# A four-stage conditional block on one core: re-ordered prologue, LoRA splits at the head of a step, last neighbour sums on TensorE

### What does this kernel compute?

```python
# x: [8, 512, 256] float32; per batch element: a mask type, a category, an expert, three scalars
def L0(x):                       # masked softmax pooling; score depends on the column l alone
    s = tanh(x @ W1 + b1) @ v
    p = softmax(where(mask[type], s[:, None, :], -1e30))   # l <= j, l >= j or l != j
    return (p @ x) / mask.sum(-1)[..., None]
def L1(x): return x @ W[cat] + b[cat]
def L2(x):                       # F = 1024 hidden features, 16 common and 16 expert LoRA ranks
    h = relu(x @ wi.T + 2 * lora(x, common_wi) + 2 * lora(x, expert_wi))
    return h @ wo.T + 2 * lora(h, common_wo) + 2 * lora(h, expert_wo)
def L3(y):                       # reflecting second differences along features and tokens
    return zX * lap_features(y) + zY * lap_tokens(y) + zR * y * (1 - y)
x = x + L0(x); x = x + L1(x); x = x + L2(x); out = x + L3(x)
```

### Which lines change?

The loads of the prologue are re-ordered, and the small ones go to ScalarE's queue. TensorE's prologue has more warm-up matmuls; logits(0) takes the fp32 row maxima with an fp32 selector instead of three bf16 parts, and projections 1 to 3 stand later. The expert's LoRA factors for b + 2 are loaded in the middle of step b, and their first split (round_lora and split_lora of n, 0) stands near the head of the step. The second maxima are scanned during step 0, from a copy in SBUF, and parted into bf16 by POOL. The last element's neighbour sums are matmuls with a scaled neighbour matrix (neighbours_last), fp32, in place of transfers and some vector operations. fold_bank puts the first two folds of element 0 into the rb banks, and split_x1 works in two halves. The first matmul of logits(n) for n < 2 and the final sums are shown in part.

```diff
-            sp.dma_start(b1v[:, :], b1v_d).then_inc(s["ld_w1"], 16)
-            sp.dma_start(ids[:, :], ids_d).then_inc(s["ld_ids"], 16)
             load_xn(0, 0)
-            load_xT(2)
-            load_xT(3)
             sp.wait_ge(s["ld_ids"], 16)
             load_mask(0)
-            load_xT(4)
-            load_xT(5)
-            load_wc(0, 0)
             for raw, common_d in ((la_raw, la_common_d), (lb_raw, lb_common_d)):
                 sp.dma_start(raw[0:4 * RC, :], common_d).then_inc(s["ld_common"], 16)
             load_lora(0)
+            load_xT(2)
+            load_xT(3)
+            load_wc(0, 0)
             sp.dma_start(wi[:, :, :], wi_d).then_inc(s["ld_wi"], 16)
+            sp.dma_start(wo[:, :, :], wo_d).then_inc(s["ld_wo"], 16)
+            load_xT(4)
+            load_xT(5)
             load_xT(6)
+            load_xn(1, 1)
             load_xT(7)
-            sp.dma_start(wo[:, :, :], wo_d).then_inc(s["ld_wo"], 16)
             for b in range(1, B):
                 load_mask(b)
-            load_xn(1, 1)
+
+            sp.dma_start(nbr[:, :, :], nbr_d).then_inc(s["ld_nbr"], 16)
...
-            def step(b, l3=True, xn_left=True):
+            def step(b, l3=True, left=True):
                 slot = b & 1
-                load_lora(b + 1)
                 if l3:
                     shift(b - 1)
                 load_wc(b + 1, 1 - slot)
-                if xn_left:
+                if left:
+                    load_lora(b + 2)
                     load_xn(b + 2, slot)
                 if l3:
                     store(b - 1)
 
+            load_lora(1)
             step(0, l3=False)
...
+                    if n == 0:
+                        pe.wait_ge(s["rowmax_done"], 1)
+                        pe.wait_ge(s["sel_f_done"], 4)
+                        pe.wait_ge(s["diag_first"], 16)
+                    else:
+                        pe.wait_ge(s["diag_rest"], 16 * (B - 1))
+                    pe.matmul(xb[1][:, :], sel_f[:, n, :], rowmax[0][:, 0:S], start=True, stop=False)
...
+            def neighbours_last():
+
+                pe.wait_ge(s["nbr_done"], 1)
+                for c in (1, 0):
+                    pe.wait_ge(s["end_x3"], 2 - c)
+                    mm = pe.matmul(tb_[:, c, :], nbr_end[:, c, :], x3[:, 1 - c, :], start=True, stop=c == 0)
+                mm.then_inc(s["end_near"], 1)
+                for to, at in ((slice(1, S), slice(0, S - 1)), (slice(0, S - 1), slice(1, S)), (slice(0, 1), slice(1, 2)),
+                               (slice(S - 1, S), slice(S - 2, S - 1))):
+                    mm = pe.matmul(tb_[:, 1, to], nbr_end[:, C, :], x3[:, 1, at], start=False, stop=to.start == S - 1)
...
-            keep_warm(12)
-            pe.wait_ge(s["ld_w1"], 32)
+            keep_warm(18)
+            pe.wait_ge(s["ld_w1"], 16)
             project(0)
+            keep_warm(3)
             score_rows(0)
             score(0)
+            keep_warm(12)
+            logits(0)
+            spread_blocks()
+            spread_rows()
+            carry_sums(0, 0)
             project(1)
-            spread_maxima(0)
-            project(2)
-            carry_sums(0, 0)
-            logits(0)
-            score(1)
             pool_block(0, 0)
             pool_block(0, 1)
-            project(3)
+            score(1)
+            fold(0, FOLDS[0])
             pool_block(0, 2)
             pool_block(0, 3)
-            score(2)
+            fold(0, FOLDS[1])
             for j in range(J):
                 turn(0, j)
-            score(3)
-            score_rows(1)
-            fold(0, FOLDS[0])
-            fold(0, FOLDS[1])
+            project(2)
             layer1(0)
             fold(0, FOLDS[2])
             fold(0, FOLDS[3])
+            score(2)
+            project(3)
...
             tanh(0)
             split_h(0)
-            tanh(1)
             act.wait_ge(s["ld_cf"], 16)
-            place_mid(0)
+            exps(0)
             spread_e(0)
             spread_coef(0)
             round_carry(0)
-            exps(0)
             round_coef(0)
-            tanh(2)
-            split_wc(0)
             act.wait_ge(s["ld_common"], 2 * 16)
             round_lora(0, 0)
-            tanh(3)
+            tanh(1)
+            split_wc(0)
             round_lora(0, 1)
+            split_w(0, 0)
             split_x1(0)
-            split_w(0, 0)
             split_w(0, 1)
+            tanh(2)
             bias_x2(0)
             split_w(0, 2)
             split_w(0, 3)
+            tanh(3)
             split_h(1)
...
                 relu_hidden(b, 0)
+                if not first and not last:
+                    round_lora(n, 0)
                 relu_hidden(b, 1)
                 if first:
                     split_w(b, 4)
                     split_w(b, 5)
+                    round_lora(n, 0)
+                    copy_rows()
                 if isinstance(b, int) and b == 1:
                     round_coef(1)
-                if not first:
+                split_w(b, 6)
+                split_w(b, 7)
+                if last:
                     linear(b - 1)
-                    split_w(b, 6)
-                    split_w(b, 7)
-                if last:
                     for k in range(2, KF):
                         relu_hidden(b, k)
                     return
+                relu_hidden(b, 2)
+                if not first:
+                    linear(b - 1)
                 round_carry(n)
                 exps(n)
-                relu_hidden(b, 2)
-                round_lora(n, 0)
-                if first:
-                    split_w(b, 6)
-                    split_w(b, 7)
                 relu_hidden(b, 3)
...
-                    link(v.scalar_tensor_tensor(out=t_quad[:, c, :], in0=x3[:, 1 - c, :], scalar=z_x, in1=t_lin[:, c, :],
-                                                op0=ALU.mult, op1=ALU.add))
+                v.wait_ge(s["end_y"], 3)
+                link(v.scalar_tensor_tensor(out=t_quad[:, 0, :], in0=t_y[:, 0, :], scalar=z_y, in1=t_lin[:, 0, :],
+                                            op0=ALU.mult, op1=ALU.add))
                 v.wait_ge(s["stored"], 16 * b)
-                for c in (1, 0):
-                    v.wait_ge(s["end_y"], 3 * (c + 1))
-                    link(v.scalar_tensor_tensor(out=t_quad[:, c, :], in0=t_y[:, c, :], scalar=z_y, in1=t_quad[:, c, :],
-                                                op0=ALU.mult, op1=ALU.add))
-                    v.wait_ge(end_shifted[c], SHIFTS // C * 16)
-                    v.scalar_tensor_tensor(out=t_out[:, c, :], in0=x3_next[:, c, :], scalar=z_x, in1=t_quad[:, c, :],
-                                           op0=ALU.mult, op1=ALU.add).then_inc(s["out_done"], 1)
+                for c, sums in enumerate((t_quad, t_lin)):
+                    v.wait_ge(s["end_near"], c + 1)
+                    v.tensor_tensor(t_out[:, c, :], tb_[:, c, :], sums[:, c, :], ALU.add).then_inc(s["out_done"], 1)
...
             row_types()
+            counts()
             blocked_rows()
-            counts()
             v.wait_ge(s["zeros_done"], 1)
-            scan_rows(0)
+            scan_before(0)
+            scan_behind(0)
             join_maxima(0)
             scores_in(0)
-            part_high(0)
-            part_mid(0)
+            block_maxima(0)
             spread_in(0)
-            part_low(0)
+            split_p(0)
             split_carry(0)
+            split_coef(0)
+            counts_by_block()
+            split_lora(0, 0)
+            finish_x1(0, 0)
             scores_in(1)
-            split_p(0)
-            split_coef(0)
-            finish_x1(0, 0)
-            split_lora(0, 0)
-            finish_x1(0, 1)
-            scores_in(2)
-            split_lora(0, 1)
-            split_x1(0)
-            scores_in(3)
             v.wait_ge(s["ld_wi"], 16)
             add_w(0, 0)
+            finish_x1(0, 1)
             add_w(0, 1)
+            reaction()
+            split_x1(0)
+            split_lora(0, 1)
             split_x2(0, (0,))
             split_x2(0, (1,))
             v.wait_ge(s["ld_wo"], 16)
             add_w(0, 2)
             add_w(0, 3)
-            reaction()
-            scan_rows(1)
+            scores_in(2)
 
             def step(b, last=False):
                 n = b + 1
                 first = isinstance(b, int) and b == 0
                 split_hidden(b, 0)
+                if not first and not last:
+                    split_lora(n, 0)
+                split_hidden(b, 1)
                 if first:
-                    join_maxima(1)
+                    scores_in(3)
                     add_w(b, 4)
                     add_w(b, 5)
-                split_hidden(b, 1)
-                if not first:
-                    add_w(b, 6)
-                    add_w(b, 7)
+                    split_lora(n, 0)
+                    fill_rows(m3)
+                add_w(b, 6)
+                add_w(b, 7)
                 if last:
```

(147 more changed lines are left out.)

110 lines of the change are left out of this document (55 added, 55 removed).

### What did one profiled run look like?

The page is one execution under the profiler, slowest core; times in us unless marked ns, Lnnn a source line. Parts: engine busy times, 40 slices in busy tenths (PEclk is TensorE's granted clock), DMA queues, the critical chain, the costliest instruction groups (busy, mean ns, idle before and its releaser), DMA issues.

```text
span 309.1 us, 4914 instructions
## 1 busy us (share of the span) xinstructions
PE 275.8 (89%) x1322; PEld 210.8 (68%) x1330; DVE 232.0 (75%) x362; ACT 173.2 (56%) x293; POOL 195.9 (63%) x157
## 2 busy tenths in 40 slices
PE   5876967889898999899989998999999999999960
PEld 1333555578676887788768876887788876888840
DVE  4672669796959975897679777977797869874366
ACT  1226354945585577746775568556945594465220
POOL 2221036586259955997399839993899469935632
PEclk9767799999999999999999999999999999999995
DMA  7799252030023016300830064006400530012023
GB/s 232 293 250 397 65 119 68 1 74 13 0 75 97 1 61 164 102 2 1 219 106 0 0 188 135 0 0 170 137 16 0 158 98 0 0 71 68 0 102 104
DMA packets 15923, 27.71 MB, mean 90 GB/s; under 512 B 4786, under 2 KB 9266, under 8 KB 15650
## 3 DMA queue, kind: packets, MB, share of 16 engines
q1 hardware_dynamic: 15186, 27.26, 29.6%
q10 hardware_dynamic: 720, 0.24, 0.3%
HBM read 19.10 MB, written 4.19 MB: 75 GB/s over the span
## 4 chain that ended last, share of the span: by engine, by line
PE 62%; DVE 18%; ACT 9%; issue 7%; DMA 2%; DVEq 1%; SPq 0%; ACTq 0%
PE rb L331 7%; PE rb L333 7%; PE rb L332 7%; PE ob L331 6%; PE ob L332 6%; PE ob L333 6%; PE xb L331 4%; PE xb L333 3%; PE xb L332 3%; DVE lb L966 3%; DVE w_sum L987 3%; ACT xb L630 3%; PE tb L473 3%; PE ob L342 2%; PE tb L447 2%
## 5 line engine op out<-in xcount | busy, mean ns | idle before, releaser
L699 ACT ACTIVATE hid_hi<-rb 128x512 fp32r<-128x512 f32 x64 | 38.1, 597 | 62.3 <-PE rb L333 62.2
L1167 POOL TENSOR_TENSOR wi_lo<-w_sum,wi_hi 128x512 fp32r<-128x512 f32 x32 | 40.8, 1295 | 45.5 <-ACT wi_hi L706 45.5
L993 DVE SCALAR_TENSOR_TENSOR hid_lo<-rb,hid_hi 128x512 fp32r<-128x512 f32 x64 | 43.8, 685 | 26.4 <-ACT hid_hi L699 26.3
L1167 POOL TENSOR_TENSOR wo_lo<-w_sum,wo_hi 128x512 fp32r<-128x512 f32 x32 | 48.2, 1527 | 24.1 <-ACT wo_hi L706 24.1
L331 PE MATMUL ob<-hid_hi,wo_hi 128*128 128x512 f32 x128 | 52.3, 408 | 1.7 <-DVE hid_lo L993 1.0
L331 PE MATMUL rb<-x_hi,wi_hi 128*128 128x512 f32 x128 | 50.3, 393 | 2.2 <-POOL wi_lo L1167 1.3
L332 PE MATMUL ob<-hid_lo,wo_hi 128*128 128x512 f32 x128 | 50.2, 392 | 0.0
L333 PE MATMUL ob<-hid_hi,wo_lo 128*128 128x512 f32 x128 | 50.0, 391 | 0.0
L332 PE MATMUL rb<-x_lo,wi_hi 128*128 128x512 f32 x128 | 50.0, 390 | 0.0
L333 PE MATMUL rb<-x_hi,wi_lo 128*128 128x512 f32 x128 | 49.9, 390 | 0.0
L331 PEld LDWEIGHTS ob<-hid_hi,wo_hi 128*128 128x128 f32 x128 | 24.1, 188 | 8.6 <-issue 2.7
(11 more groups left out here) (154 smaller groups left out, 553.5 us busy)
## 6 DMA issues: line engine op xcount, KB each, us to landing
scratch<-xT_dram SPq DMA_DIRECT2D x8, 512.0 KB, 6.3
xn<-xn_dram SPq DMA_DIRECT2D x8, 512.0 KB, 4.1
x_next<-x SPq DMA_DIRECT2D x16, 224.0 KB, 2.6
out_dram<-scratch SPq DMA_DIRECT2D x7, 512.0 KB, 2.6
la_raw<-la_expert_dram SPq DMA_DIRECT2D x8, 320.0 KB, 4.0
lb_raw<-lb_expert_dram SPq DMA_DIRECT2D x8, 320.0 KB, 5.0
wc_raw<-wc_dram SPq DMA_DIRECT2D x8, 256.0 KB, 2.6
wi<-wi_dram SPq DMA_DIRECT2D x1, 1024.0 KB, 8.7
```

Source lines behind the costliest of these rows:

```text
L699: act.activation(hid_hi[:, k % 2, :], rb[k % 2][:, :], ACT.Relu).then_inc(s["hid_hi_done"], 1)
L993: v.scalar_tensor_tensor(out=hid_lo[:, k % 2, :], in0=rb[k % 2][:, :], scalar=0.0, in1=hid_hi[:, k % 2, :].bitcast(F32), op0=ALU.max, op1= ...
L1167: pool.tensor_tensor(wfold(FOLDS[i], "lo"), w_sum[:, i % WS, :], wfold(FOLDS[i], "hi").bitcast(F32), ALU.subtract).then_inc(s["w_lo_done"], 1)
```

### What were the times without the change?

| | |
|---|---|
| median of three runs | 312.19 us |
| profiled execution's own time | 310.95 us |
| its span | 309.1 us |
| TensorE (PE) busy | 275.8 us, 89% |
| VectorE (DVE) busy | 232.0 us, 75% |
| POOL busy | 195.9 us, 63% |
| ScalarE (ACT) busy | 173.2 us, 56% |
| first hidden matmul of element 0 begins | 46.25 us |
| granted TensorE clock, 7.9 to 18.0, 18.0 to 29.3, 29.3 to 45.0 us | 0.83, 0.66, 0.81 |
| TensorE busy, 45 to 65 us | 14.67 of 20 us |
| TensorE busy, 133 to 167 us (a steady step) | 33.06 of 34 us |
| TensorE busy, 297 to 309 us | 1.63 of 12 us |

### What was predicted before the run?

TensorE bounds the steady steps (busy about 33 of each 34 us); prologue, first step and tail are chains through all engines. Prologue 9, steps 4 to 5, first step none, tail 2: together about 16 us, 312.2 to 296 us, range 289 to 303.

### What happened to the run time?

New time over old: 0.963, so faster.

The changed kernel takes 296.53 us, the median of four runs (295.64 to 298.74), against 310.69 us for the kernel before (307.19 to 312.51): a ratio of 0.963 with a 95% interval of 0.953 to 0.974. The ratio compares fast executions alone, which for the kernel before are those of 307.19 and 309.20 us here. The profiled execution took 296.04 us with a span of 294.2 us; before it was 310.95 us and 309.1 us. Both differences are 14.9 us, so the gain between these two executions can be read from their traces; between the medians it is 14.2 us.

A forecast was written before the change was run, and what follows sets the result against it.

The forecast's parts named there:

- The prologue, forecast 9 us: Start to the first hidden matmul, at 46.25 us before: expected about 9 us earlier in sum.
- Two projections of 3.6 us: Prologue: project(2) and project(3) go out from ahead of the pooling blocks, taking 7.2 us off the chain.
- moved work: Prologue: score(1), a fold, and project(2) and (3) around layer1 take back 1 to 2 us.
- a split of the maxima and a block reduction: Prologue: the three-way bf16 split of the maxima and a block reduction leave the chain, about 2 us.
- The 1 us that the first projection was to win from the loads: Prologue: the 5.74 us wait for the b1v load shortens by about 1 us, with fewer loads ahead.
- The steps, forecast 4 to 5 us: Steady steps: most of TensorE's waits for the split LoRA tile and its weight load go, 4 to 5 us.
- the earlier loads and the early split: Steps: loads issued a step ahead and the first split at the step's head remove most LoRA waits, 4 to 5 us.
- The first step, forecast no change: First step: gains (the lb wait) and the new part_maxima on POOL were expected to cancel.
- POOL's parting of the maxima: Steps: in the strongest way to miss, this POOL work delays the next step's weights; no separate size given.
- The tail, forecast 2 us: Tail, an 8.5 us chain from the last output matmul to the final vector operation: gain about 2 us.
- Four vector operations: Tail: four of its vector operations go, about 3 us, and the shifting transfers with them.
- The strongest way to miss: Steps: early split delays second hidden split, output(1) stalls TensorE 2 to 3 us a step; ends near 309 us.

### Why was the prediction right?

The forecast was 296 us, from 16 us of gain; 296.5 us was measured, and the two profiled executions are 14.9 us apart. The main cause is the shorter prologue: the first hidden matmul starts 9.7 us earlier (46.25 to 36.56 us) of 14.9 us in all. The steps gave 3.9 us (3.4 us in five of them, 0.5 us behind those) and the tail 2.8 us, and the first step took 1.5 us back. That the sum came so near is in part luck: misses in the terms offset each other, and TensorE's clock, which the forecast did not count, made up for work that did not leave the prologue.

**The prologue, forecast 9 us, measured 9.7 us, by a partly different mechanism.** Two projections of 3.6 us (eight matmuls each, of two elements) were to leave the chain, 7.2 us, and moved work was to take back 1 to 2 us. But the chain holds three projections before and after: 10.8 us of them before, 5.6 us after, 1.9 us each. Projections 2 and 3 left the place between the row maxima and the pooling's end for places near the category layer, where TensorE was granted full clock; that alone puts 3.7 us back into the chain. These are the lines at which the stretches begin, of the kernel before and then of the changed kernel: first pooling block, category layer, first hidden matmul.

```profile
29.35 0.55 PE L331 MATMUL xb<-h_hi,p_hi 128*128 128x258 f32 x1 [2.53 <-DVE coef L933]
...
41.58 0.40 PE L331 MATMUL xb<-x_hi,wc_hi 128*128 128x512 f32 x1
...
46.25 0.47 PE L331 MATMUL rb<-x_hi,wi_hi 128*128 128x512 f32 x1 [1.25 <-POOL wi_lo L1167]
```

```profile
21.91 0.36 PE L334 MATMUL xb<-h_hi,p_hi 128*128 128x258 f32 x1 [0.21 <-DVE coef L976]
...
30.50 0.47 PE L334 MATMUL xb<-x_hi,wc_hi 128*128 128x512 f32 x1 [0.35 <-issue]
...
36.56 0.50 PE L334 MATMUL rb<-x_hi,wi_hi 128*128 128x512 f32 x1
```

The stretch from the start to the first pooling block fell from 29.4 to 21.9 us: projection 2 left it (3.6 us), projection 0 took 1.6 us less, and the other 2.2 us were not taken apart (the forecast had 2 us there, for a split of the maxima and a block reduction). The one from there to the category layer fell from 12.2 to 8.6 us, and the one from there to the first hidden matmul grew from 4.7 to 6.1 us, since projection 3 stands there now.

The clock is part of the gain: projection 0 ran at 1.2 GHz before (3.58 us) and at 2.4 GHz after (1.94 us), and between 18 and 30 us the granted clock went from 0.65 to 1.00. With the warm-up matmuls of before put back into the changed kernel, the first hidden matmul starts at 39.6 us: 6.6 of the 9.7 us stay, and projections 2 and 3 take 1.9 us still. The other 3.1 us went with the new warm-ups, in single executions; the two other traces with the new prologue start it at 37.6 and 37.8 us. Warm-ups alone in the kernel before brought no gain in time, ratio 1.002 (0.998 to 1.007). There the first pooling block started 4.8 us earlier, but projection 3, among the pooling blocks, waited 2.1 us for its load and then ran at 1.2 GHz, and 1.65 us were left at the first hidden matmul. So the new order is the larger part, and without it the clock's gain is mostly lost. The full speed of projection 0 is not proper to the change: it ran in 1.94 us, from 7.96 us, also in an execution with the old prologue.

The 1 us that the first projection was to win from the loads did not come: it starts at 7.83 instead of 7.88 us, right behind 18 warm-up matmuls. With 12 of them in the changed kernel it starts at 7.57 us, so the loads gave 0.3 us at most; the old prologue shows 7.42 to 7.96 us in three executions.

**The steps, forecast 4 to 5 us, measured 3.9 us.** TensorE's 0.8 us wait for the split LoRA factors did go, and a step fell from 31.9 to 31.1 us. But the prediction credited the earlier loads and the early split alone, and that step failed: with these alone put into the kernel before, a step took 31.7 us and the kernel's ratio was 0.998 (0.994 to 1.002), because TensorE then waits 1.0 us for the third hidden split. The change also puts that split ahead of the carry sums and the exponentials, and the wait does not appear there. No run moved the third split alone, so it is argued, not shown, that this second move is what makes the first pay. With the LoRA split alone put back behind the exponentials in the changed kernel, a step takes about 37.3 us and the kernel 332.2 us. The early split does not pay by itself in the old order, and the new order needs it.

**The first step, forecast no change, measured +1.5 us.** TensorE's wait for the split LoRA factors shrank from 2.08 to 0.55 us, and a new wait of 2.29 us came, for the split of x1, which stands behind the second maxima on VectorE. With the clock at 1.00 these cancel as forecast. POOL's parting of the maxima, which the prediction suspected, is not what ends this wait: it runs from 67.88 us to past 72 us, and the wait ends at 68.21 us. The remaining 1.5 us is the clock after the wait: the granted clock between 66 and 72 us was 0.72, and the matmuls started 0.43 us apart instead of 0.23. With the warm-ups of before in the changed kernel, and with the tail of before in it, the same stretch has the same wait (2.29 and 2.31 us), and the clock stayed at 1.00; both reach the carry sums of element 2 41.4 us after the first hidden matmul, against 42.9 us. With the LoRA split put back behind the exponentials the clock fell as well, after 2.28 us, and it was 42.8 us. So the clock's share is one of single executions. The stretch with the wait, of the changed kernel and then with the old warm-ups:

```profile
66.00:72.00 6.00, 3.79 (x10) 3.05 (x11) 2.70 (x5) 1.24 (x2) 5.71 (x6) 0.72 0.00 0
```

```profile
69.00:74.00 5.00, 2.72 (x12) 2.30 (x13) 2.97 (x6) 1.29 (x2) 4.79 (x5) 1.00 0.00 0
```

**The tail, forecast 2 us, measured 2.8 us.** Four vector operations were to leave, about 3 us, and the fp32 matmuls to take some back. From the first addition to the end it fell from 10.9 to 8.1 us, and with the old tail put back into the changed kernel it is 10.9 us again. The matmuls take 4.0 us in the chain, but the linear terms on ScalarE and VectorE run beside them.

**The strongest way to miss** by the prediction was that the early split would delay the second hidden split and stall TensorE 2 to 3 us a step. In the changed kernel the second hidden split of step 1 starts at 81.74 us, behind the LoRA split, and no wait of TensorE for it follows. A wait of that kind came for the third split, 1.0 us a step, where the LoRA split was moved without the rest.

What stays open: the share of each single move within the 6.6 us of the prologue was not tried apart, and neither were the moves within the steps beside the LoRA part.

### What carries over to other kernels?

Moving one operation ahead in an in-order queue moves every operation behind it back; find out which of those is the next to be waited for, and move that one too, or the gain can turn into a new wait of the same size, as 0.8 us of waiting turned into 1.0 us here. When a change both re-orders a prologue and fills its gaps, read the clock with the chain: the same eight matmuls cost 3.6 or 1.9 us, and work that seems to have left the chain may only be shorter elsewhere in it. A gain early in a chain is lost again where the next work waits for a transfer: of 4.8 us from warm-ups alone, 1.65 us outlived one projection's load. A wait of some 2 us on TensorE may cost more than itself (1.5 us after 2.29 us here, in two executions of four), so a difference of 1.5 us between two single executions is not yet one between two kernels.

### What did the runs show of the hardware?

Waits of the same length ended in different clocks. After 2.08 us of idle TensorE in the first step, the kernel before kept 2.4 GHz and the same kernel with more warm-ups did not (0.88 between 55 and 65 us). After 2.29 us the changed kernel fell to 1.2 GHz for about 3 us (0.51 between 68.0 and 71.4 us), and with the old warm-ups it stayed at 2.4 GHz. Ahead of the first projection 1.87 and 1.89 us of idle kept the clock and 2.26 us lost it, each in one execution. The Trainium skill's page "TensorE: Matmul & The Clock Gate", section "Part 1: The HAM clock gate", says of the rise to full clock that its place is run-variable, as the gate does not count from the kernel's own start. These traces show the same of the fall, with 2.29 us of idle followed by 0.72 once and by 1.00 once, in stretches of the same work.

A 512-column fp32 neighbour sum took 0.98 us (1.96 us for two) at a granted clock of 1.00, where an fp32r matmul of the same shape starts the next after 0.23 us.
